# Separate slot regions for two mixture layers, and shared products moved from ahead of the tiles to behind them and into the next stage

**Profile.** The page is one execution under the profiler, slowest core; times in us unless marked ns, Lnnn a source line. Parts: engine busy times, 40 slices in busy tenths (PEclk is TensorE's granted clock), DMA queues, the critical chain, the costliest instruction groups (busy, mean ns, idle before and its releaser), DMA issues. The chain is left out here.

```text
span 794.6 us, 14310 instructions
## 1 busy us (share of the span) xinstructions
PE 708.9 (89%) x4174; PEld 459.7 (58%) x4174; DVE 450.1 (57%) x1792; ACT 389.4 (49%) x955; POOL 294.2 (37%) x312
## 2 busy tenths in 40 slices
PE   5998999989999997999977699998899988789991
PEld 3446666464455455666453378656677765468651
DVE  5562333359866561333369743338997866563338
ACT  3831444324545711434246446535788877446530
POOL 0473244412212571343506745550011132655550
PEclk9999999999999998999985999999999998899996
DMA  8944344369999993444287355525000011345529
GB/s 286 327 162 127 91 144 125 101 229 352 351 351 351 352 352 108 122 137 123 86 309 318 130 160 169 159 95 192 1 1 1 1 57 37 116 157 169 155 87 316
DMA packets 102202, 137.19 MB, mean 173 GB/s; under 512 B 12240, under 2 KB 91152, under 8 KB 101520
## 3 DMA queue, kind: packets, MB, share of 16 engines
q1 hardware_dynamic: 88688, 98.52, 39.8%
q0 software_dynamic: 13440, 37.77, 13.2%
HBM read 57.41 MB, written 78.84 MB: 171 GB/s over the span
## 5 line engine op out<-in xcount | busy, mean ns | idle before, releaser
L664 POOL DMA_INDIRECT f_result_rows<-arena x152 | 146.3, 962 | 186.1 <-ACT arena L858 167.0
L664 POOL DMA_INDIRECT slot_rows<-XN,slots x128 | 124.3, 971 | 139.8 <-DVE slots L1861 77.4
L1145 PE MATMUL bank<-XT,f_s 128*128 128x512 f32 (+1 forms) x256 | 124.3, 634 | 0.5 <-DMA f_s<-in_f_s 0.5
L1387 PE MATMUL bank<-w,arena 128*128 (+1 forms) x352 | 97.7, 480 | 0.0
L851 ACT ACTIVATE arena<-bank 128x128 f32<-128x128 f32 (+1 forms) x152 | 45.0, 296 | 98.2 <-PE bank L1387 57.9
L858 ACT ACTIVATE arena<-bank 128x256 f32<-128x256 f32 x152 | 54.5, 383 | 61.4 <-PE bank L1416 46.7
L1302 PE MATMUL bank<-w,arena 128*64 (+1 forms) x448 | 81.9, 386 | 0.1
L1145 PEld LDWEIGHTS bank<-XT,f_s 128*128 128x128 f32 (+1 forms) x256 | 48.5, 198 | 57.4 <-issue 56.6
L1387 PEld LDWEIGHTS bank<-w,arena 128*128 128x128 f32 (+1 forms) x352 | 50.5, 175 | 29.0 <-issue 9.8
L2147 DVE TENSOR_TENSOR arena<-arena,bank 128x176 f32<-128x176 f32 (+2 forms) x108 | 26.6, 274 | 70.2 <-ACT arena L851 69.0
L1302 PEld LDWEIGHTS bank<-w,arena 128*64 128x64 f32 (+1 forms) x448 | 53.0, 161 | 13.9 <-issue 1.6
(11 more groups left out here) (227 smaller groups left out, 1286.3 us busy)
## 6 DMA issues: line engine op xcount, KB each, us to landing
slot_rows<-zeros SPq DMA_DIRECT2D x16, 2312.0 KB, 20.3
arena<-slot_rows SPq DMA_DIRECT2D x104, 136.0 KB, 3.0
XN<-f_result_rows SPq DMA_DIRECT2D x32, 256.0 KB, 5.3
Y<-f_result_rows SPq DMA_DIRECT2D x32, 256.0 KB, 6.1
arena<-slot_rows SPq DMA_DIRECT2D x96, 68.0 KB, 2.5
w<-in_f_w SPq DMA_DIRECT2D x1, 4096.0 KB, 16.7
w<-in_f_w SPq DMA_DIRECT2D x1, 2816.0 KB, 13.9
f_result_rows<-arena POOLq DMA_INDIRECT x152, 2.5
```

Of the source, the lines that this page charges most:

```text
L664: pool.indirect_dma_start(out=dst, out_offset=bass.IndirectOffsetOnAxis(ap=idx, axis=0), in_=src, in_offset=None).then_inc(done.sem, 16)
L1145: last = pe.matmul(bank[b + n % 2][0:kp, :], w[:, k, c * P:c * P + kp], XT[:, k, g * GW:(g + 1) * GW], start=(k == 0), stop=(k == KD - 1))
L1387: last = pe.matmul(of_tile(2, j, 2 * m.H)[lanes], p_xT[p % 2][:, 2 * i + k, lanes], L["w13"][:, k, e, :], start=(k == 0), stop=(k == KD - 1))
```

**Old kernel.**

| | us |
|---|---|
| median of 3 runs | 795.32 (791.82 to 795.70) |
| profiled execution, its own time | 796.67 |
| span in the profile | 794.6 |
| PE busy | 708.9 (89%) |
| DVE busy | 450.1 (57%) |
| ACT busy | 389.4 (49%) |
| POOL busy | 294.2 (37%) |
| clears, 16 of 2312 KB, issued by SyncE | 174.4 to 283.7 |
| the last eight of them, on SyncE's queue | 62.24 |

**Task.**

```python
x = x + 0.5 * f0(layernorm(x))      # 8 experts of 176, shared hidden 352
x = x + h(layernorm(x))
x = x + 0.5 * f0(layernorm(x))
x = x + 0.5 * f1(layernorm(x))      # 16 experts of 128, shared hidden 128
x = x + a(layernorm(x))
x = x + 0.5 * f1(layernorm(x))
# a mixture, for each token:
scores = sigmoid(x @ gate_w); idx = top_2(scores + bias); w = scores[idx] / sum(scores[idx])
routed = sum(w[e] * (silu(x @ W1[e]) * (x @ W3[e])) @ W2[e] for e in idx)
shared = (silu(x @ s1) * (x @ s3)) @ s2
```

**Change tried.** Each layer gets its own buffer of rows. The first f0 stage no longer leads to a clear of f0's regions; instead the second f0 stage also fills the 128 rows behind each expert's last row (`ends`, `filled`), as the first one does. Of f1's 16 regions, 12 are cleared where all 16 were, and the other four in quarters, one behind each row load of tiles 8 to 23 of the second f0 stage. The second f0 stage (`lends`) makes nine `shared_up` products before its tiles and three behind them, and only group 2's `shared_down` there; the four token tiles of group 3's `shared_down` are made one by one in the first f1 stage: tile 0 while the experts of its group 0 are chosen, tile 1 behind that group's positions, tiles 2 and 3 in group 1. The shared products of f1 that stood in these pauses move one group on. `shared_hidden` of the last `shared_up` and the adds of groups 2 and 3 move to the f1 stage too. GpSimd's scatters of groups 1 and 2 no longer wait for TensorE's logits in the second f0 stage.

```diff
--- before.py
+++ after.py
@@ -303,7 +303,8 @@
         bank = [ctx.enter_context(nc.psum_tensor(f"bank{i}", [P, 512], F32)) for i in range(8)]
 
 
-        x_rows = nc.dram_tensor("slot_rows", (MAXE * SPACE, ROW), F32, kind="Internal").ap()
+        x_of = {n: nc.dram_tensor(n + "_slot_rows", (L["m"].E * SPACE, ROW), F32, kind="Internal").ap()
+                for n, L in LAYERS.items()}
         y_slots = nc.dram_tensor("result_slots", (MOE1.TILES * P, D), F32, kind="Internal").ap()
         y_rows = {n: nc.dram_tensor(n + "_result_rows", (2 * T + L["m"].TILES * P, D), F32, kind="Internal").ap()
                   for n, L in LAYERS.items()}
@@ -347,7 +348,7 @@
         root_set = sem("root_set")
         numbers_set = sem("numbers_set")
         zeros_set = sem("zeros_set")
-        regions_zero = [sem("low_regions_zero"), sem("high_regions_zero")]
+        regions_zero = sem("regions_zero")
         routers_set = sem("routers_set")
 
 
@@ -395,7 +396,7 @@
                 totals |= dict(combined1=NTT, slotted=NG, rl_psum=NG, rl_copied=NG, lg_psum=NG, scored=NG,
                                route=ROUTE_STEPS + 3 * (tiles // 4) + (FIRST_STEPS if m.FIRST else 0), both=NG, carried=NG, pos_psum=NG, listed=1, list_psum=1, experts=1, starts=1,
                                up=NG * nk, silu=NG * nk, hid=NG * nk, down=NTT, shared_added=NTT)
-                if prev is None:
+                if kind == "f0":
                     totals |= dict(ends=1, filled=16 * m.E)
                 totals |= dict(dest=tiles // 4)
                 totals |= {k: tiles for k in ("r_xT_psum", "r_xT", "r_up", "r_silu", "r_hid", "r_hT_psum",
@@ -434,6 +435,16 @@
 
             return s["prev"] is not None and s["prev"]["kind"] == "a"
 
+        BLOCKS = SPACE // P
+        CLEARED_EARLY = 12
+        CUTS = (0, 4, 8, 12, BLOCKS)
+        LATE_CLEARS = [(e, first, end) for e in range(CLEARED_EARLY, MOE1.E) for first, end in zip(CUTS, CUTS[1:])]
+        CLEARS = CLEARED_EARLY + len(LATE_CLEARS)
+
+        def region_blocks(e):
+
+            return x_of["f1"][e * SPACE:(e + 1) * SPACE, :].rearrange("(t p) d -> p t d", p=P)
+
         def behind_recurrence(s):
 
             return s["prev"] is not None and s["prev"]["kind"] == "h"
@@ -470,9 +481,24 @@
         HELD = {"f0": 2, "f1": 2}
         HELD_UP = {len(MOE0.KS): 11, len(MOE1.KS): 2}
 
+        def lends(s):
+
+            return s is not None and s["kind"] == "f0" and s["next"]["kind"] == "f1"
+
+        def held_up(s):
+
+            m = LAYERS[s["kind"]]["m"]
+            return len(m.KS) * (NG - 1) if lends(s) else HELD_UP[len(m.KS)]
+
+        def ups_behind(s, g):
+
+            return 2 * g - 1 - (1 if lends(s) and g else 0)
+
         def down_bank(s, g, half):
 
             held = g - HELD[s["kind"]]
+            if lends(s) and held >= 0:
+                return bank[((2, 4), (3, 5))[held][half]]
             if s["kind"] == "f1":
                 return bank[((2, 4), (6, 7), (6, 7), (4, 5))[g][half]]
             return bank[(6, 7)[half] if held < 0 or held % 2 == 0 else (4, 5)[half]]
@@ -551,8 +577,9 @@
                     continue
                 tiles = LAYERS[s["kind"]]["m"].TILES
                 E = LAYERS[s["kind"]]["m"].E
-
-                if s["prev"] is None:
+                x_rows = x_of[s["kind"]]
+
+                if s["kind"] == "f0":
                     sp.wait_ge(*s["ends"](1))
                     _, ends = nc.values_load_multi_w_load_instructions(
                         f_end[0:1, 0:E], engines=(mybir.EngineType.SP,), min_val=0, max_val=E * SPACE - P,
@@ -620,6 +647,10 @@
                 sp.wait_ge(*s["first_starts" if m.FIRST else "starts"](1))
                 for j in range(tiles):
                     load_rows(j)
+                    if s["next"] and s["next"]["kind"] == "f1" and R <= j < R + len(LATE_CLEARS):
+                        e, first, end = LATE_CLEARS[j - R]
+                        sp.dma_start(region_blocks(e)[:, first:end, :],
+                                     zeros[:, :].unsqueeze(1).broadcast_to((P, end - first, ROW))).then_inc(regions_zero, 16)
                     if m.PAIRED and j == R - 1:
                         for p in range(RESTS):
                             load_rest(p)
@@ -637,10 +668,9 @@
                     sp.dma_start(XN[:, 2 * u:2 * u + 2, 0:D], first[u]).then_inc(s["y_in"][u].sem, 16)
                     sp.dma_start(Y2[:, 2 * u:2 * u + 2, :], second[u]).then_inc(s["y_in"][u].sem, 16)
                 if s["prev"] is None:
-                    for e in range(MAXE):
-                        sp.dma_start(x_rows[e * SPACE:(e + 1) * SPACE, :].rearrange("(t p) d -> p t d", p=P),
-                                     zeros[:, :].unsqueeze(1).broadcast_to((P, SPACE // P, ROW))
-                                     ).then_inc(regions_zero[e // MOE0.E], 16)
+                    for e in range(CLEARED_EARLY):
+                        sp.dma_start(region_blocks(e), zeros[:, :].unsqueeze(1).broadcast_to((P, BLOCKS, ROW))
+                                     ).then_inc(regions_zero, 16)
                 if s["kind"] == "f0" and stages[n + 1]["kind"] == "f1":
                     load_now(sp, "f1_experts")
 
@@ -669,7 +699,7 @@
                 if early(s) and g == 0:
                     pool.wait_ge(*s["prev"]["s_psum"](12 + t))
                 elif s["kind"] == "f0":
-                    if g in (1, 2) and t == 0:
+                    if g in (1, 2) and t == 0 and not lends(s):
                         pool.wait_ge(*s["lg_psum"](g + 2))
                     elif g == 3 and t == 0:
                         pool.wait_ge(*s["up"](9))
@@ -720,14 +750,12 @@
 
                 for g in range(NG):
                     pool.wait_ge(*s["slotted"](g + 1))
-                    if n == 2 and g == 0:
-                        pool.wait_ge(regions_zero[0], 16 * MOE0.E)
                     if n == 3 and g == 0:
-                        pool.wait_ge(regions_zero[1], 16 * (MAXE - MOE0.E))
+                        pool.wait_ge(regions_zero, 16 * CLEARS)
                     for i in range(GT * g, GT * (g + 1)):
                         in_turn(s, g, i - GT * g)
                         for k in range(2):
-                            scatter(x_rows, slots[:, k, i:i + 1], XN[:, i, :], s["rows_out"][1 if g == NG - 1 else 0])
+                            scatter(x_of[s["kind"]], slots[:, k, i:i + 1], XN[:, i, :], s["rows_out"][1 if g == NG - 1 else 0])
 
                 for j in range(tiles):
                     if j % 4 == 0:
@@ -812,8 +840,8 @@
                     if not (early(s) and g == EARLY):
                         copy_pairs(s, g, (0, 1))
                     if g and nk > 1:
-                        shared_silu(2 * g - 2)
-                        shared_silu(2 * g - 1)
+                        for n in range(max(ups_behind(s, g) - 1, 0), ups_behind(s, g) + 1):
+                            shared_silu(n)
                     if g == 0 and nk > 1:
                         stdev(s, g + 1)
                     if nk == 1:
@@ -830,8 +858,8 @@
                     if nk == 1:
                         for n in beside_choice(g):
                             shared_silu(n)
-                made_already = 2 * NG - 2 if nk > 1 else HELD_UP[nk]
-                for n in range(made_already, HELD_UP[nk]):
+                made_already = ups_behind(s, NG) - 1 if nk > 1 else HELD_UP[nk]
+                for n in range(made_already, held_up(s)):
                     shared_silu(n)
 
 
@@ -913,7 +941,7 @@
                         split_pair(a)
                 for j in range(m.TILES - m.OUT_LAG, m.TILES):
                     y(j)
-                for n in range(HELD_UP[nk], NG * nk):
+                for n in range(held_up(s), NG * nk):
                     shared_silu(n)
 
             def recurrence(s):
@@ -1133,12 +1161,15 @@
                                      start=False, stop=(i == GT - 1), skip_group_check=True)
                 last.then_inc(s["pos_psum"].sem, 1)
 
+            lent = {}
+
             def mixture(s):
                 L = LAYERS[s["kind"]]
                 m = L["m"]
                 E, nk = m.E, len(m.KS)
 
                 def shared_half(n, w, b):
+
                     g, c = n // nk, n % nk
                     kp = m.KS[c]
                     for k in range(KD):
@@ -1158,22 +1189,27 @@
                     shared_gate(n)
                     shared_rest(n)
 
+                def shared_down_tile(g, t):
+                    for c, kp in enumerate(m.KS):
+                        last = pe.matmul(down_bank(s, g, t // 2)[:, t % 2 * D:(t % 2 + 1) * D],
+                                         f_HT[0:kp, (g * nk + c) % HTS, t * P:(t + 1) * P],
+                                         L["s2"][0:kp, c, :], start=(c == 0), stop=(c == nk - 1))
+                    last.then_inc(s["down"].sem, 1)
+
                 def shared_down(g):
                     pe.wait_ge(*s["hid"](nk * (g + 1)))
```

(77 more changed lines are left out.)

**Predicted.** Before the second f0 stage's tiles it took TensorE, then GpSimd's scatters, as the bound; 5.9 us gained at the first turn less 1 us lost in f1 is 4.9 us, so 790.4 us, range 786 to 796.

**After the run.** Change in run time: +0.64%.

The changed kernel takes 798.08 us (median of 11 runs, 795.25 to 802.97), the kernel before 794.82 us in the same comparison (11 runs, 791.00 to 796.42). The ratio of the means is 1.0064, with a 95% interval of 1.0041 to 1.0087: about 5 us slower. By the medians it is 3.3 us: the eleven runs of the changed kernel lie in two groups, six from 795.25 to 798.08 us and five from 801.79 to 802.97, and the profile (797.13 us) is of the first group; the mean granted clock of TensorE is 0.962 to 0.966 in the first and 0.950 to 0.960 in the second, and what lowers it is not shown.

A forecast was written before the change was run, and what follows sets the result against it.

The forecast's parts named there:

- the clears between the tiles: Second f0 stage: four late regions cleared while its tiles run cost nothing, as rows are loaded eight tiles ahead.
- strongest way to the other side: Second f0 tiles: sixteen quarter clears take about 31 us of SyncE; 10 us reaching TensorE gives 800.4 us; slower 0.12.
- The step on the 3.6 us ahead of the tile lists: Second f0 stage: putting off one shared up product brings lists, held down product and last scatters 3.6 us earlier.
- The 2.3 us: Second f0 stage, last scatter to first row load: without the high-region clears this stretch is 2.3 us shorter.
- The step behind the tiles: After second f0 tiles: 7.2 us more up products, half of 10.55 us down products gone; remainder fills 1.92 us wait, nothing lost.
- The loss in the first f1 stage: Between choice 1 and its positions: two down tiles take about 5.3 us at half clock against 3.62, about 1 us lost.
- The second fill of the ends: Second f0 stage: filling the region ends costs SyncE 4.25 us but lies beside the scatters, so nothing lost.

**Why the prediction was wrong.**

It said 790.4 us, 4.9 us gained; the change costs about 5 us by the ratio of the means, 1.0064, and 3.3 us by the medians (798.08 against 794.82 us).

**Main cause: the clears between the tiles.** The prediction held that the four regions cleared between the tiles of the second f0 stage cost nothing, as rows are loaded eight tiles ahead. This is the step that failed. The tiles took 92.56 us in place of 87.38, 5.2 us more. With the clears between the tiles taken away (and 9 of 17 blocks of every region cleared early instead) the changed kernel took 793.63 us and the tiles 88.06 us; with the late clears and no product moved, the kernel took 796.66 us and the tiles 94.32, against 792.10 and 86.49 with the late clears replaced by the short early ones. In the tiles behind the first TensorE never waited for rows. What was late is a load that the prediction left out of its sum: the last 48 rows of an expert's second weights, 48 KB, which SyncE issues behind the row loads and of which only three pairs of tiles are held. In the changed kernel SyncE's timeline around the first late one reads:

```profile
324.10 0.49 SPq L622 DMA_DIRECT2D arena<-f_slot_rows  x1
324.63 1.03 SPq L652 DMA_DIRECT2D f_slot_rows<-zeros  x1
325.84 0.52 SPq L622 DMA_DIRECT2D arena<-f_slot_rows  x1
326.40 1.12 SPq L652 DMA_DIRECT2D f_slot_rows<-zeros  x1
328.91 0.33 SPq L644 DMA_DIRECT2D arena<-in_f_w  x1
```

and TensorE's:

```profile
334.12 0.76 PE L1470 MATMUL bank<-w,arena 48*128 x1 [2.32 <-DMA arena<-in_f_w]
```

Before, the same load was issued here:

```profile
326.88 0.33 SPq L617 DMA_DIRECT2D arena<-in_f_w  x1
```

The weights are issued 23.8 us after the first turn (before: 326.88 - 307.64 = 19.2), because SyncE first issues eight clears, and TensorE gets them 5.2 us after the issue, where the landings on record in the tiles of before are 1.8 to 3.5 us. Without its wait of 2.32 us TensorE would have used them 26.7 us after the first turn. By an estimate from these numbers, issued at 19.2 us they would have been in time even with the slow landing (24.4 us). In all TensorE waits 3.8 us for such loads, and the clock falls behind the longest wait (0.74 of full speed from 335 to 340 us). With the same clears issued by ScalarE on its own queue 0.9 us of these waits were left, with the DMA engines as full as ever (share 1.09, 362 GB/s), and the kernel took 793.93 us, its tiles 89.50.

There the load was issued 20.9 us after the first turn, and in the two kernels with short early clears and none between the tiles after 18.3 and 19.9 us. But with ScalarE's clears it landed 6.5 us after its issue, no sooner than behind the clears. So what the traces show is SyncE's own time: the sixteen clears held it for 12.15 us, and it came late to the small loads. The Trainium skill, "DMA: Bandwidth & Descriptors", section "Queues, rings and completion order", says that each DMA engine consumes one queue's descriptors in ring order and takes turns between queues packet by packet, and that SyncE and ScalarE own one such row each. By that rule a load would land sooner beside the clears than behind them; the traces do not bear it out for this load: 6.5 us beside the clears, against 5.2 behind them, and 6.0 behind them with no product moved. As ScalarE's clears also began earlier (0.7 us after the first turn in place of 8.4), the two runs do not separate what full DMA engines, ring order and the earlier start each do to the landing; that stays open. Cutting the clears finer does not help: in 28 pieces behind 28 row loads they held SyncE for 15.44 us, left 3.6 us of waits, and the kernel took 799.05 us.

The prediction did name this as its strongest way to the other side, SyncE's time between the loads, at 800.4 us; it took 31 us of SyncE's time where the sixteen clears took 12.15, put 10 us of waits on it where the tiles lost 5.2, and gave slower a chance of only 0.12. The bound that it used for "nothing", eight tiles ahead, was that of another load.

**The step on the 3.6 us ahead of the tile lists failed too.** It had the first turn 5.9 us earlier, 3.6 of them from the shared up product put off and 2.3 from the clears that were gone. It came 2.7 us earlier, from the stage's first router product (59.00 against 61.70 us). The 2.3 us are right: the last scatter was issued at 299.63, as before at 299.67, and the first row load followed the end of it by 1.7 us (302.30) in place of 4.0; with the regions apart and no product moved it came after 59.44 us. Most of the 3.6 us vanished on TensorE before the tile lists: these came 42.7 us after the first router product, before 43.0. Taking a product out of the choice stretch only opened a pause in front of the group whose tokens were not yet normalised, and behind the pause the clock fell:

```profile
257.23 0.66 PE L1116 MATMUL bank<-ident,XN 128*128 128x128 f32 x4 [1.00 <-DVE XN L1849]
258.43 0.88 PE L1116 MATMUL bank<-ident,XN 128*128 128x128 f32 x4 [0.54 <-ACT XN L789]
259.10 5.29 PE L1176 MATMUL bank<-XT,f_s 128*96 128x512 f32 x8
```

The pauses are 1.54 us where 0.43 stood before, and the product that follows takes 5.29 us where one takes 3.60 at full clock: 1.1 and 1.7 us of the 3.6 given back. From 255 to 265 us the granted clock is 0.83 of full speed (before 1.00), between the two levels of 1.2 and 2.4 GHz. The last scatters still wait for the first held down product, and that came at the same time. The pause does not always bring the clock down: of the five profiled kernels with the moved products, all with pauses of 1.5 us here, four show 5.29 us for that product, and one, with 9 of 17 blocks of each region cleared early and no late clears, shows 3.60. There 1.8 us were gained on the way to the first turn (57.57 us after the first router product, against 59.40 in the same kernel with no product moved). But 1.6 were lost again in the tiles, whose first 10 us ran at 0.57 in place of 0.83 behind a wait of 4.62 us in place of 0.95: the second product put off, 3.6 us between the lists and the rows, was turned into idle time.

**The step behind the tiles was right.** 7.2 us more of up products and half of the down products gone were to fill a 1.92 us wait and cost nothing. From the end of the tiles to the next stage's first turn of tokens it took 16.26 us (397.64 to 413.90), before 15.98 (395.02 to 411.00): 0.3 us, and 0.49 us of the wait are left.

**The loss in the first f1 stage was about right in size, wrong in place.** One us was forecast, from the two down tiles in the choice pause of group 1 at half clock. Those 12 products took 2.76 us, at full clock: TensorE was granted 1.00 from 415 to 430 us, where it had 0.50 before. That is luck of this execution: in two other kernels with the same moves they took 4.44 us. Nothing came of it either, as the positions behind them still waited 1.96 us for VectorE (before 0.70). Most of the loss came at the last group, where a whole up product now stands ahead of the positions, at about half clock:

```profile
448.99 5.91 PE L1176 MATMUL bank<-XT,f_s 128*128 128x512 f32 x8
454.74 0.29 PE L1227 MATMUL bank<-arena,ones 128*128 128x16 f32 x2
```

The first lists come 38.2 us after the stage's first router product (454.74 - 416.59), before 33.8 (447.52 - 413.69): 1.6 of these 4.4 us are there when the last group's router product starts (30.5 us after the first, before 28.9), the other 2.8 come behind it. The first tile of f1 is turned after 42.7 us in place of 41.2. Only 1.5 us are left there because TensorE waited 2.64 us for the first rows before, and not at all now. The whole stage took 0.9 us more than before, and 1.5 us more with the moved products than without in the two kernels with short early clears.

**The second fill of the ends cost nothing, as said, but only beside the change's other part.** It holds SyncE for 4.41 us, beside the scatters. With all sixteen clears put back early the fill stood behind them on the queue, its last piece landed 8.5 us after its issue, the first row load followed the last scatter by 8.0 us instead of 1.7, and the kernel took 799.67 us although its tiles took 87.23 us.

**What to carry to other kernels.**

A prefetch depth covers only the load that it was counted for: before bulk transfers are slipped between loads, list every load that the same engine issues with its own slack, the smallest included, and count what each bulk transfer holds the issuing engine. In this kernel the clears cost less when an engine issued them that issues no urgent load (793.93 against 798.08 us), and about as little when they were fewer and early (793.63, and 792.10 without the moved products), though clearing 9 of 17 blocks holds for this input only. And before work is taken from an engine ahead of a wait, see who ends that wait; if it is another engine's chain, the work comes back as idle time and, as four of five traces here show, may come back at a lower clock too.

**What was not expected of the hardware.**

The DMA engines at a share of 1.07 to 1.09 and about 360 GB/s for 25 to 30 us cost TensorE little by themselves: 89.50 us of tiles with the clears on ScalarE's queue, against 87.38 without any. The first late load of 48 KB took 5.2 and 6.0 us from issue to use behind the clears on one queue and 6.5 us to land beside them on another, where 1.8 to 3.5 us are on record without them. Issuing a clear of 544 or 680 KB held SyncE for 0.76 us on average (12.15 us for sixteen).
